# One transformer layer on eight cores: last pair's head and query sums moved from TensorE to VectorE, gate by Silu, loads and instruction lists in another order

**Profile.** The page is one execution under the profiler, slowest core; times in us unless marked ns, Lnnn a source line. Parts: engine busy times, 40 slices in busy tenths (PEclk is TensorE's granted clock), DMA queues, the critical chain, the costliest instruction groups (busy, mean ns, idle before and its releaser), DMA issues.

```text
span 99.8 us, 2031 instructions; the slowest of 8 cores (99.6 to 100.0 us)
## 1 busy us (share of the span) xinstructions
PE 92.2 (92%) x716; PEld 86.1 (86%) x716; DVE 65.3 (65%) x164; ACT 68.5 (69%) x191; POOL 42.4 (43%) x76
## 2 busy tenths in 40 slices
PE   3998989999998999799989999999999999999940
PEld 3985649999997899599689799999999999999930
DVE  0077399999699956999983699686889126220201
ACT  3105999960395878899999998787682673534690
POOL 5066300199637955537545468706220281302000
PEclk9999999999999999999999999999999999999998
DMA  2889998996000000000000000000000001010101
GB/s 47 199 130 233 377 300 217 425 412 250 23 7 0 7 0 0 0 0 0 0 7 3 0 0 0 0 7 0 0 0 7 7 0 53 0 53 0 56 10 53
DMA packets 3884, 7.18 MB, mean 72 GB/s; under 512 B 416, under 2 KB 2080, under 8 KB 3616
## 3 DMA queue, kind: packets, MB, share of 16 engines
q1 hardware_dynamic: 3440, 6.70, 21.4%
q10 hardware_dynamic: 432, 0.33, 1.6%
HBM read 3.88 MB, written 0.52 MB: 44 GB/s over the span
## 4 chain that ended last, share of the span: by engine, by line
PE 63%; ACT 17%; DVE 11%; POOL 3%; issue 3%; DVEq 0%; POOLq 0%; ACTq 0%
PE ps L1003 15%; PE ps L1005 15%; PE ps L913 7%; PE ps L984 6%; PE ps L1021 5%; PE ps L878 5%; PE ps L928 4%; ACT L546 4%; DVE kv_prods L294 2%; PE ps L882 2%; PE ps L902 2%; ACT token_factor L573 2%; POOL rstd_attn L448 1%; DVE qkv_sb L745 1%; ACT attn_u L563 1%
## 5 line engine op out<-in xcount | busy, mean ns | idle before, releaser
L657 ACT ACTIVATE h_act<-ps,columns_sb 128x256 f32<-128x256 f32 x32 | 14.9, 474 | 8.6 <-PE ps L1005 8.5
L1003 PE MATMUL ps<-gate_act_hi,h_hi 128*128 128x256 f32 x64 | 16.1, 287 | 0.0
L1003 PE MATMUL ps<-h_act_hi,h_hi 128*128 128x256 f32 x64 | 16.0, 286 | 0.0
L1005 PE MATMUL ps<-gate_act_lo,h_hi 128*128 128x256 f32 x64 | 15.6, 280 | 0.0
L1005 PE MATMUL ps<-h_act_lo,h_hi 128*128 128x256 f32 x64 | 15.6, 280 | 0.0
L913 PE MATMUL ps<-kv_prods,ident 128*128 128x128 f32 x128 | 14.9, 276 | 0.2 <-DVE kv_prods L294 0.2
L913 PEld LDWEIGHTS ps<-kv_prods,ident 128*128 128x128 f32 x128 | 14.5, 192 | 0.3 <-ACT qkv_sb L526 0.3
L1003 PEld LDWEIGHTS ps<-gate_act_hi,h_hi 128*128 128x128 f32 x64 | 12.0, 188 | 0.4 <-issue 0.3
L1003 PEld LDWEIGHTS ps<-h_act_hi,h_hi 128*128 128x128 f32 x64 | 12.1, 188 | 0.2 <-issue 0.2
L1005 PEld LDWEIGHTS ps<-h_act_lo,h_hi 128*128 128x128 f32 x64 | 12.1, 188 | 0.0
L1005 PEld LDWEIGHTS ps<-gate_act_lo,h_hi 128*128 128x128 f32 x64 | 12.1, 188 | 0.0
(11 more groups left out here) (114 smaller groups left out, 209.0 us busy)
## 6 DMA issues: line engine op xcount, KB each, us to landing
h_full<-in_h_t SPq DMA_DIRECT2D x2, 1024.0 KB, 13.8
h_hi<-h_full SPq DMA_DIRECT2D x2, 1024.0 KB, 7.8
f_full<-in_f_t SPq DMA_DIRECT2D x1, 512.0 KB, 9.7
f_hi<-f_full SPq DMA_DIRECT2D x1, 512.0 KB, 8.3
out<-x SPq DMA_DIRECT2D x3, 128.0 KB, 2.1
w_sb<-in_w SPq DMA_DIRECT2D x1, 320.0 KB, 8.9
wqk_sb<-in_wqk SPq DMA_DIRECT2D x1, 256.0 KB, 3.5
xs<-in_x ACTq DMA_DIRECT2D x2, 128.0 KB, 4.2
```

Of the source, the lines that this page charges most:

```text
L657: nc.scalar.activation(act_full[name][:, p % 2, j, :], bank(name, p, j)[:, 0:PTOK], ACT.Gelu, scale=scale[:, j:j + 1]).then_inc(full_ready ...
L1003: nc.tensor.matmul(to, w_hi[what][:, w_at], act_hi[source][:, p % 2, k, :], start=(k == 0), stop=False)
L1005: last = nc.tensor.matmul(to, w_hi[what][:, w_at], act_lo[source][:, p % 2, k, :], start=False, stop=(k == NC - 1))
```

**Starting point.**

| what | value |
|---|---|
| time, median of 3 runs | 102.11 us (102.08 to 102.2) |
| the profiled execution's own time | 102.09 us |
| its span, slowest core | 100.0 us |
| TensorE (PE) busy | 92.2 us, 92% |
| VectorE (DVE) busy | 65.3 us, 65% |
| ScalarE (ACT) busy | 68.5 us, 69% |
| GpSimd (POOL) busy | 42.4 us, 43% |
| PE on the chain that ended last | 63% |
| mean granted TensorE clock, cores | 0.991 to 1.000 |

**Reference program.**

```python
# x: (16, 512, 128); H = 16 heads of HD = 8
x = x + layernorm(attn(layernorm(x)))
x = x + layernorm(ffn(layernorm(x)))

def attn(x):
    xn = rms(x, g1)
    Q, K, V = (xn @ W.T, in 16 heads of 8)
    pQ, pK = elu(Q), elu(K)
    Q1, Q2 = split(pQ, 2, axis=-1)
    K1, K2 = split(pK, 2, axis=-1)
    kv1 = einsum('bshe,bshd->bsed', K1, V) * SCALE   # per token, summed over the heads
    kv2 = einsum('bshe,bshd->bsed', K2, V) * SCALE
    a = einsum('bshe,bsed->bshd', Q1, kv1) - lmb * einsum('bshe,bsed->bshd', Q2, kv2)
    a = (1 - LAMBDA_INIT) * rms(a, g2)               # over the 8 elements of a head
    a = rms(a, g3) + a
    return gelu(a @ W1.T) @ W2.T + a

def ffn(x):                                          # 128 -> 512 -> 512 -> 512 -> 128
    h = silu((x @ w1.T) * s1) * ((x @ w2.T) * s2)
    h = gelu((h @ h1.T) * hs1)
    h = gelu((h @ h2.T) * hs2)
    return (h @ w3.T) * s3
```

**Patch.** Tiles 6 and 7 (the last pair) leave the identity matmuls: their products are laid out so that a `tensor_reduce` on VectorE sums them, and they use a second copy of the projection weights with another order of columns. The gate is one Silu on ScalarE in place of a tanh on ScalarE and a step on VectorE, so ScalarE's tables are loaded eight times in place of seven. The columns are loaded ahead of the projection weights, which come as 384 columns without W1; W1 has its own load. The matmuls that keep TensorE going read zeros in place of the identity. The lists of all engines and the bank table are written anew; the feed-forward part of pairs 0 and 1 comes together, and so does that of pairs 2 and 3.

```diff
+    TILES_ON_PE = (0, 1, 2, 3, 4, 5)
     KV_HALVED = ()
-    W_HALVED = (0, 3, 5, 6, 7,)
-    ROOTS_ON_POOL = [("in", 0), ("in", 1), ("in", 2), ("in", 3), ("tok", 0), ("attn", 0), ("tok", 1), ("mid", 0),
-                     ("tok", 2), ("attn", 1), ("mid", 1), ("attn", 2), ("tok", 3), ("mid", 2), ("attn", 3),
+    W_HALVED = (0, 5,)
+    ROOTS_ON_POOL = [("in", 0), ("in", 1), ("in", 2), ("in", 3), ("tok", 0), ("tok", 1), ("attn", 0), ("attn", 1),
+                     ("mid", 0), ("mid", 1), ("tok", 2), ("tok", 3), ("attn", 2), ("attn", 3), ("mid", 2),
...
-            sp.dma_start(wqk1_sb[:, :], wqk1).then_inc(wqk1_loaded, 16)
             sp.dma_start(columns_sb[:, :], columns).then_inc(columns_loaded, 16)
-            sp.dma_start(xs[:, PAIR * 2:, :], x_v[:, PAIR * 2:, :]).then_inc(x_loaded[2], 16)
-            sp.dma_start(rows_sb[:, :], rows.partition_broadcast(PT)).then_inc(rows_loaded, 16)
+            sp.dma_start(wqkv[:, :], wqk1[:, 0:3 * E]).then_inc(wqkv_loaded, 16)
+            sp.wait_ge(x_loaded[1], 16)
+            sp.dma_start(w1[:, :], wqk1[:, 3 * E:]).then_inc(w1_loaded, 16)
...
+            if t not in TILES_ON_PE:
+                k_ap = qkv_sb[:, t, E:QK].rearrange("p (e h) -> p e h", h=H)[:, None, :, :].broadcast_to([PT, HD, HD, H])
+                v_ap = qkv_sb[:, t, QK:].rearrange("p (d h) -> p d h", h=H)[:, :, None, :].broadcast_to([PT, HD, HD, H])
+                compute.tensor_tensor(kv_prods[:, t % KV_RING, :].rearrange("p (d e h) -> p d e h", d=HD, e=HD),
+                                      k_ap, v_ap, ALU.mult).then_inc(kv_prods_ready[t], 1)
+                return
...
+            if t not in TILES_ON_PE:
+                engine.wait_ge(kv_summed[t], 1)
+                q_ap = qkv_sb[:, t, 0:E].rearrange("p (h e) -> p h e", e=HD)[:, :, None, :].broadcast_to([PT, H, HD, HD])
+                kv_ap = kv_sb[:, t, :].rearrange("p (d e) -> p d e", e=HD)[:, None, :, :].broadcast_to([PT, H, HD, HD])
+                compute.tensor_tensor(w_prods[:, t % W_RING, :].rearrange("p (h d e) -> p h d e", e=HD, h=H),
+                                      q_ap, kv_ap, ALU.mult).then_inc(w_tile_ready[t], 1)
+                return
...
-                nc.scalar.activation(act_full["gate"][:, p % 2, j, :], bank("gate", p, j)[:, 0:PTOK], ACT.Tanh,
-                                     scale=half_f1_scale[:, j:j + 1]).then_inc(tanh_ready, 1)
+                nc.scalar.activation(act_full["gate"][:, p % 2, j, :], bank("gate", p, j)[:, 0:PTOK], ACT.Silu,
+                                     scale=f1_scale[:, j:j + 1]).then_inc(silu_ready, 1)
...
+            load_x(0); load_x(1); load_x(2); load_rows(); load_table(EXP_AND_LN); copy_x_t(0); copy_qkv(0)
+            copy_qkv(1); elu_exp(0); lambda_exp(); copy_qkv(2); copy_by_component(); copy_qkv(3); elu_exp(1)
+            copy_qkv(4); rests(0); copy_qkv(5); copy_qkv(6); elu_exp(2); copy_qkv(7); rests(1); elu_exp(3); rests(2)
+            squares(0); head_rstd_of(0); token_squares(0); squares(1); head_rstd_of(1); token_squares(1)
+            copy_attn_3t(0); token_factors(1); load_table(GELU); mlp_gelu(0); copy_attn_3t(1); block_squares(0)
+            mlp_gelu(1); squares(2); block_squares(1); mid_squares(0); load_table(EXP_AND_LN); head_rstd_of(2)
...
+            squares(3); mid_squares(1); head_rstd_of(3); load_table(SILU); silu(0, 0); token_squares(2); silu(0, 1)
+            silu(0, 2); silu(0, 3); high("gate", 0, 1); high("gate", 0, 2); high("gate", 0, 3); token_squares(3)
+            silu(1, 0); silu(1, 1); silu(1, 2); token_factors(2); token_factors(3); silu(1, 3); load_table(GELU)
+            gelu("h1", 0, 0); gelu("h1", 0, 1); mlp_gelu(2); gelu("h1", 0, 2); high("h1", 0, 2); mlp_gelu(3)
...
+            def kv_head_sums(t):
+                dve.wait_ge(kv_prods_ready[t], 1)
+                nc.vector.tensor_reduce(kv_sb[:, t, :], kv_prods[:, t % KV_RING, :].rearrange("p (g h) -> p g h", h=H),
+                                        X_AXIS, ALU.add).then_inc(kv_summed[t], 1)
...
+            def w_sums(t):
+                dve.wait_ge(w_tile_ready[t], 1)
+                nc.vector.tensor_reduce(attn_sb[:, t, :], w_prods[:, t % W_RING, :].rearrange("p (g e) -> p g e", e=HD),
+                                        X_AXIS, ALU.add).then_inc(attn_ready[t // PAIR], 1)
...
-            def silu(p, j):
-                dve.wait_ge(tanh_ready, NC * p + j + 1)
-                chunk = act_full["gate"][:, p % 2, j, :]
-                nc.vector.scalar_tensor_tensor(chunk, chunk, 1.0, bank("gate", p, j)[:, 0:PTOK], ALU.add, ALU.mult
-                                               ).then_inc(silu_ready, 1)
...
-            gain_centre(); statistics_in(0); statistics_in(1); copy_x_t(0); copy_x_t(1); statistics_in(2)
-            statistics_in(3); lambda_products(); copy_x_t(2); elu(0); kv_products(1); kv_products(0); elu(1)
-            lambda_sum(); kv_products(2); second_queries(1); kv_products(3); scale_w3(); elu(2); second_queries(0)
-            w_products(0); w_products(1); w23_sum_of(); kv_products(5); w_products(2); head_sums(0); gain_heads(0)
-            heads(0); second_queries(2); token_gains(0); w_products(3); tokens_by_gain(0); elu(3); w_halves(3)
-            copy_attn_3t(0); w_products(4); w_products(5); flag(); gain_heads(1); head_sums(1); w_halves(5); heads(1)
-            block_residual(0); second_queries(3); head_sums(2); gain_heads(2); tokens(1); heads(2); normalise_mid(0)
-            w_products(6); xn2_low(0); w_products(7); w_halves(7); silu(0, 0); tokens(2); silu(0, 1); gate(0, 0)
-            gate(0, 1); silu(0, 2); block_residual(1); gate(0, 2); silu(0, 3); high("gate", 0, 2); gate(0, 3)
...
+            zeros_of(); gain_centre(); statistics_in(0); statistics_in(1); copy_projections(); statistics_in(2)
+            copy_x_t(1); statistics_in(3); copy_x_t(2); copy_x_t(3); lambda_products(); elu(0); kv_products(0)
+            kv_products(1); elu(1); lambda_sum(); kv_products(3); kv_products(2); scale_w3(); second_queries(0)
+            elu(2); second_queries(1); w_products(0); w_products(1); w23_sum_of(); w_products(2); elu(3)
+            w_products(3); gain_heads(0); head_sums(0); kv_products(7); heads(0); kv_products(6); head_sums(1)
+            gain_heads(1); token_gains(0); heads(1); tokens_by_gain(0); tokens_by_gain(1); second_queries(3)
+            second_queries(2); w_products(4); w_products(5); tokens(1); kv_head_sums(6); flag(); w_products(6)
+            kv_head_sums(7); block_residual(0); w_sums(6); head_sums(2); w_sums(7); block_residual(1)
+            normalise_mid(0); normalise_mid(1); head_sums(3); gain_heads(2); xn2_high(0); xn2_low(0); normalise_mid(2)
+            normalise_mid(3); heads(2); gain_heads(3); xn2_high(1); gate(0, 0); xn2_low(1); high("gate", 0, 0)
+            gate(0, 1); gate(0, 2); gate(0, 3); low("gate", 0, 1); low("gate", 0, 2); low("gate", 0, 3); gate(1, 0)
+            gate(1, 1); gate(1, 2); high("gate", 1, 0); tokens(2); low("gate", 1, 0); high("gate", 1, 2)
+            high("gate", 1, 1); tokens(3); copy_attn_3t(2); gate(1, 3); high("gate", 1, 3); copy_attn_3t(3)
+            low("gate", 1, 3); high("h1", 0, 0); low("gate", 1, 2); low("h1", 0, 0); block_residual(2)
...
-                    nc.tensor.matmul(ps[:, BANKS - 1, 0:PT], ident[:, :], ident[:, :], start=True, stop=True)
+                    nc.tensor.matmul(ps[:, BANKS - 1, 0:PT], zeros[:, :], zeros[:, :], start=True, stop=True)
...
-            keep_clock(10); transpose_x(0); centre_projections(); transpose_x(1); keep_clock(2); qkv(0); qkv(1)
-            transpose_x(2); transpose_x(3); qkv(2); qkv(3); qkv(4); qkv(5); qkv(6); qkv(7); keep_clock(1); kv_sums(0)
-            kv_sums(1); w_sums(1); w_sums(0); kv_sums(2); w_sums(2); transpose_attn_3(0); w_sums(3); mlp_up(0)
-            total_rests(); keep_clock(1); mlp_down(0); w_sums(4); w_sums(5); kv_sums(3); transpose_attn_3(1)
-            transpose_xn2(0)
...
+            keep_clock(8); centre_projections(); transpose_x(0); transpose_x(1); qkv(0); qkv(1); transpose_x(2)
+            transpose_x(3); qkv(2); qkv(3); qkv(4); qkv(5); qkv(6); qkv(7); keep_clock(2); kv_sums(0); kv_sums(1)
+            w_sums(1); w_sums(0); w_sums(2); w_sums(3); kv_sums(2); transpose_attn_3(0); total_rests(); keep_clock(1)
+            mlp_up(0); w_sums(4); transpose_attn_3(1); mlp_down(0); mlp_up(1); w_sums(5); mlp_down(1)
...
-                mlp_up(1); gate_chunk(0, 0, exact); gate_chunk(0, 1, exact); mlp_down(1); gate_chunk(0, 2, exact)
-                gate_chunk(0, 3, exact); transpose_attn_3(2); w_sums(7); w_sums(6); mlp_up(2)
-                hidden_start("h1", 0, exact); mlp_down(2); transpose_xn2(1); hidden_chunk("h1", 0, 0, exact)
...
+                keep_clock(11); transpose_xn2(0); keep_clock(4); gate_chunk(0, 0, exact); transpose_xn2(1)
+                gate_chunk(0, 1, exact); gate_chunk(0, 2, exact); gate_chunk(0, 3, exact); gate_chunk(1, 0, exact)
```

(49 more changed lines are left out.)

252 lines of the change are left out of this document (128 added, 124 removed).

**Predicted.** TensorE was taken to bound the kernel before; now VectorE's list ends at 45.6 us, then 50 us of matmuls, 0.7 us of waits and a 5.64 us tail make the span 1.9 us longer: 104.0 us, between 100.7 and 106.0.

**Outcome.** The edit cost 3.6% of the run time.

| what | before | after |
|---|---|---|
| time, median of 4 runs each | 102.09 us (101.76 to 102.2) | 105.58 us (105.37 to 105.8) |
| ratio to before, 95% interval | | 1.0359 (1.0316 to 1.0402) |
| the profiled execution's own time | 102.09 us | 105.8 us |
| spans of the eight cores | 99.6 to 100.0 us | 98.1 to 104.0 us |
| granted TensorE clock of the cores | 0.991 to 1.000 | 0.961 to 0.991 |

The kernel became 3.6% slower, 3.5 us. In all that follows a ratio takes only the runs within 1.5% of a kernel's fastest, which is too kind to kernels whose uneven cores scatter by 3% from run to run, so the median of all runs stands beside it; two runs near 114 us, in which a whole die was at a lower clock, are left out of the ranges (without them the two medians that they enter would be 104.93 in place of 105.32 us and 103.34 in place of 103.58 us).

A forecast was written before the change was run, and what follows sets the result against it.

The forecast's parts named there:

- TensorE's work: 3.7 and 1.0 us less, 3.5 us of fillers more, 1.2 us shorter in sum: 32 head-sum records (3.7 us) and net 8 query-sum records (1.0 us) leave TensorE; 15 filler matmuls (30 records, 3.5 us) come.
- VectorE's list from its first elu to the first pair's low part, 34.0 us, ends at 45.6 us: Before the feed-forward: thirteen products 15.8 us, four sums 4.9 us, some thirty smaller steps 13.3 us, from 11.6 us on.
- The start: At the kernel's start, the smaller first load and the earlier columns may give 0.5 us.
- 50 us of matmuls after the first gate, and 0.7 us of stalls: After VectorE's list: about 420 TensorE records, 50 us, to 95.6 us; waits for first two pairs' parts and Silu table 0.7 us.
- The way to the other side: VectorE's steps overlap more, first gate chunk near 43.5 us, no waits afterwards: 101.0 us; chance of faster by over 0.2%: 0.28.
- The tail of 5.64 us stays: After TensorE's last matmul, the kernel's end keeps its earlier length of 5.64 us.
- The sum: Whole kernel: last matmul at 95.6 us, waits 0.7 us, tail 5.64 us; span 1.9 us longer, time 104.0 us.

**Why the prediction was right on the direction and wrong on the reason.**

The kernel was forecast at 104.0 us, between 100.7 and 106.0 us, and measured 105.58 us. The direction held. The reason given for it, that VectorE's longer list takes back more than TensorE's shorter one gives, did not: on a core that nothing disturbs TensorE's list gains 3.8 us behind the first gate matmul, and VectorE's takes back 1.9 us. That the kernel still became slower came of things that the forecast does not name, so its direction was right by luck.

**The main cause.** The changed kernel made single cores late, and the time is that of the slowest of eight. Spans that lay between 99.6 and 100.0 us before lie between 98.1 and 104.0 us after. Three things do it. The first two were each taken away on the chip with a clear gain; the third gave one only within the scatter of the runs:

- *The last store meets an instruction fetch.* On three of eight cores the last 64 KB store took 3.2 to 3.5 us in place of 1.6 us, while a 16 KB instruction fetch of 1.1 to 1.5 us ran. Nine of the store's 144 packets, one in sixteen as there are 16 DMA engines, started only when the fetch ended. With TensorE's untaken second list left out, and the branch with it, no fetch fell there, no store was late, and the time fell from 105.58 to 103.61 us. Why the fetch comes so near the store in the changed kernel, and after it in the kernel before, no run shows. The Trainium skill, page "Runtime: NRT & Kernel Launch", section "Instruction fetch mechanics", says that engines refill their instructions in blocks of 16 KiB by DMA, and that a taken branch to a far target forces such a fetch. The trace agrees with the size (16384 bytes), and the fetches at the end went when the branch went.
- *TensorE waits, and then runs at half clock.* On every core it waited 1.9 us for VectorE ahead of the first transpose of the feed-forward input, and on five of eight the granted clock then fell to 0.5 (1.2 GHz) around the first gate matmuls, 0.7 to 1.5 us lost. With eight more filler matmuls in that wait no core fell, and the time was 103.58 us. With the number of fillers unchanged and the identity in place of zeros, three cores fell and the time was 105.11 us, so it is not the zeros that do it. The Trainium skill, page "TensorE: Matmul & The Clock Gate", section "HAM oscillation — how this bites in real kernels", says that gaps between matmuls bring the clock down, in a case with longer gaps than this one. The granted clock of 0.52 in the first 3.49 us of gate matmuls on the slowest core agrees, and here a wait of 1.9 us was enough. The same page, section "Seeing it yourself", notes that operands of zeros keep clear of a limiter of the peak current; no run here shows that limiter.
- *Late inputs reach single cores.* The eight fillers at the start end at 4.5 to 4.8 us, and on six cores TensorE then waited 0.5 to 1.9 us for the projection weights; on two the clock fell there too, and the first copy of the projections came at 7.6 to 10.5 us, against 9.0 to 9.6 us before. ScalarE's sum over the gate weights now stood ahead of the third pair, and held four cores by 1.1 to 2.2 us more. With that sum moved back, on top of the fillers in the wait, no core waited for the weights, but the time stayed (103.56 against 103.58 us). With eleven fillers at the start as well, the first gate matmul came at 43.7 to 45.2 us in place of 44.1 to 47.1 us, and the time was 102.78 us, late stores included. What this cause costs by itself is within the scatter, and why the weights land late on some cores is not shown.

With all of this at once (19 fillers in the wait and 11 at the start, the sum moved back, no branch) the changed kernel took 101.48 us, against 102.17 us for the kernel before: 0.7% less by the medians of all runs, and 0.85% less (interval 0.6 to 1.1%) by the runs near the fastest, which leaves out three of its ten. So the loss is gone; that a gain is left is likely and small. The gains of the parts do not add up exactly, since each only shows where another has not made some core late already.

Point by point:

- *TensorE's work: 3.7 and 1.0 us less, 3.5 us of fillers more, 1.2 us shorter in sum.* Right on the matmuls: the two groups went from 14.9 to 11.4 us and from 10.8 to 9.6 us. On the fillers it counted the 15 new ones and not the three that go elsewhere, so 24 records came and not 30, and TensorE has 16 records fewer in all (716 to 700). On a core at full clock it was busy for 89.2 us, against 91.6 to 92.4 us before.
- *VectorE's list from its first elu to the first pair's low part, 34.0 us, ends at 45.6 us.* Too long by 0.8 us on the best core, where it ran from 11.11 to 44.27 us. The start had gained 1.0 us there in place of 0.5 us. On the slowest core the first elu came at 12.35 us, later than before, and the list with its waits ended at 47.02 us. The price of a sum over 1024 elements, worked out as 1.2 us, was measured at 1.21 us.
- *50 us of matmuls after the first gate, and 0.7 us of stalls.* This is the term that carried the forecast and failed. At full clock it took 48.10 us from the first gate matmul to the last hidden one, with no stall, for there were 400 records and not the 420 of the forecast. Before, the same stretch had 426 records and took 51.86 us, as sums and transposes of later pairs stood in it. So with the first gate 1.9 us later (44.4 against 42.5 us) the best core still ended its hidden matmuls 1.9 us earlier, at 92.47 us against 94.36 us. The forecast had 95.6 us without the stalls.
- *The way to the other side: the first gate near 43.5 us, nothing waited for afterwards, 101.0 us.* A core without the three disturbances is nearer to this. Its span of 98.1 us would make some 100 us of time (by the 2 us between time and span), though its first gate came at 44.4 us.
- *The tail of 5.64 us stays.* Right on the best core (5.63 us), wrong on the slowest (7.54 us) by the late store.
- *The sum.* On the slowest core the first gate came 1.5 us later than forecast, the stretch behind it took 49.35 us in place of 50.7 us even with the half clock, and the tail took 1.9 us more. That is a span of 104.0 us in place of 101.9 us.
- Left out altogether: that a wait of TensorE can cost more than its length, and that the result is a maximum over eight cores. The fillers around the first transpose were read as a cost of 3.5 us, and not as a sign that the clock was at stake there.

**What to carry to other kernels.**

Where the time is that of the slowest of several cores, look at all cores: this schedule was 1.5% better on its best core and 3.6% slower. Put work that waits for a load behind everything that doesn't, and fill every wait of TensorE to its end, also the one at the start, since filling most of it still left a 1.9 us wait and the half clock after it. When all engines are done early and a core still ends late, look at how long its last store took and what else was on the DMA engines, instruction fetches included. A second copy of a list that is never taken is not free if it brings such a fetch at the end.

**What the runs showed of the hardware.**

- A wait of TensorE of 1.7 to 2.1 us was followed by half clock on some cores and not on others with the same wait to within 0.1 us: at the first gate it fell on 16 of the 32 profiled cores of the four kernels with 11 fillers ahead of the first transpose of the feed-forward input, and on none of the 40 cores of the five with 19, where 0.3 us of the wait or less was left.
- A last store of 64 KB that met an instruction fetch landed in 2.9 to 4.6 us in place of 1.6 to 1.8 us. This was so on 14 of 56 cores over the seven profiled kernels that had the new order and kept the branch, and on none of 16 without it. In all 14 exactly nine of the store's 144 packets, one in sixteen, started only at the end of the 16 KB fetch, to within 0.02 us, and the other 135 were not held up. That is what one of the 16 DMA engines would hold back while it has the fetch; the records do not name the engine.
- In four of the 14 the record of the fetch begins only 0.7 to 1.1 us after the store's first packet, when the other 135 had already started, and the nine waited all the same. Other fetches began as near to a store that was not late. What decides which stores are held is not shown.
- Loads of the same order and queue landed far apart from core to core: with the loads in the order of the kernel before, ScalarE's wait for the gate weights ended at 14.8 us on one core and at 18.2 us on another.
